# Six transformer layers on 8 cores: mean-free residual, one-instruction variance, one-instruction leaky slope

## The diff under test

The residual `z` is kept free of its row mean. On chip, the row means of the output weights `wo`, `w2` and of the bias `bo` are taken off them (`center_outputs`), and stand in a 129th column, so that column 129 of `z` gathers the mean, which the last layer's end adds back. The centring of layer 0's weights runs on VectorE in the second ternary feed-forward, that of layer l+1 in layer l, behind `ln_turned`. The variance is then one tensor_tensor_reduce of `z` with itself, and the separate subtraction of the mean goes. The keys' sums come from two products with a column of ones instead of ScalarE's accumulator, with the reciprocal taken from PSUM. The leaky slope is one ScalarE instruction (Prelu) from PSUM. In the host's packing the weights get the spare column. Some semaphores of other phases are merged into counted ones (`c_made`, `d_made`), with the same waits.

```diff
@@ -57,7 +57,9 @@
 WC = 4 * P + 2 * P + 25
 WD = 2 * FF + 2 * NE + NF * P
 WD64 = P + FF + P
-WE = 4 * P + FF + NF * P + P
+WE = 3 * P + FF
+OUTS, PM = 2 + NF, P + 1
+WE += OUTS * PM
 def x_sum_after(key, tile):
...
@@ -148,10 +151,10 @@
         def e_weights(l):
             a = w_e[:, l, :]
-            four = [a[:, i * P:(i + 1) * P] for i in range(4)]
-            w1 = a[:, 4 * P:4 * P + FF]
-            w2 = a[:, 4 * P + FF:4 * P + FF + NF * P].rearrange("p (c f) -> p c f", f=P)
-            return four, w1, w2, a[:, 4 * P + FF + NF * P:]
+            three = [a[:, i * P:(i + 1) * P] for i in range(3)]
+            w1 = a[:, 3 * P:3 * P + FF]
+            outs = a[:, 3 * P + FF:].rearrange("p (k f) -> p k f", f=PM)
+            return three, w1, outs
...
@@ -818,6 +823,10 @@
                     pe.wait_ge(S(f"e_k{t}"), l + 1)
                     last = mm(o[:, 0:P], e_v[:, t, :], e_k[:, t, :], t == 0, t == T - 1)
                 last.then_inc(S("e_c_mm"), 1)
+                o = claim(pe, ("e_ks", l), "e_krec", l + 1)
+                for t in range(T):
+                    last = mm(o[:, 0:1], e_k[:, t, :], ones[:, 0:1], t == 0, t == T - 1)
+                last.then_inc(S("e_ks_mm"), 1)
                 def q_turn(t):
                     o = claim(pe, ("e_qT", l, t), f"e_qT{t}", l + 1)
...
@@ -825,8 +834,9 @@
                     pe.transpose(o[:, 0:P], e_qe[:, t, :], ident[:, :]).then_inc(S("e_qT_mm"), 1)
                 o = claim(pe, ("e_m", l), "e_m", l + 1)
+                pe.wait_ge(S("e_out"), l + 1)
                 pe.wait_ge(S("e_ctx"), l + 1)
-                mm(o[:, 0:P], e_ctx[:, :], wo).then_inc(S("e_m_mm"), 1)
+                mm(o[:, 0:PM], e_ctx[:, :], wo).then_inc(S("e_m_mm"), 1)
                 for t in range(T):
                     q_turn(t)
                 sums = [claim(pe, ("e_y", l, t), "z_sum", 2 * T * l + t + 1) for t in range(T)]
...
@@ -834,7 +844,7 @@
                 pe.wait_ge(S("e_m"), l + 1)
                 for t in range(T):
                     pe.wait_ge(S(f"e_qT{t}"), l + 1)
-                    mm(sums[t][:, 0:P], e_qT[:, tile_cols(t)], e_m[:, :]).then_inc(S("e_y_mm"), 1)
+                    mm(sums[t][:, 0:PM], e_qT[:, tile_cols(t)], e_m[:, :]).then_inc(S("e_y_mm"), 1)
                 ln_transpose(u + 1)
                 hidden = [claim(pe, ("e_u", l, c), "e_h", NF * l + c + 1) for c in range(NF)]
...
@@ -844,7 +854,7 @@
                 order = [(c, t) for c in range(NF - 2) for t in range(T)]
                 for c, t in order + [(c, t) for t in range(T) for c in range(NF - 2, NF)]:
                     pe.wait_ge(S("e_h"), NF * l + c + 1)
-                    last = mm(y[t][:, 0:P], e_h[:, c, tile_cols(t)], w2[:, c, :], c == 0, c == NF - 1)
+                    last = mm(y[t][:, 0:PM], e_h[:, c, tile_cols(t)], w2[:, c, :], c == 0, c == NF - 1)
                     if c == NF - 1:
                         last.then_inc(S("e_d_mm"), 1)
...
@@ -899,43 +909,36 @@
             def sum_and_stats(u, add):
-                def after(count):
-                    dve.wait_ge(S("dve_own"), count)
-
-                def aggregate(t):
-                    return marked(dve.bn_aggr(mv[:, t, :], st[:, t, :]))
-
-                def stats(t):
+                def squares(t):
                     dve.wait_ge(S("z_sum"), T * (u - LN_OF["E"] - 1) + t + 1)
-                    return marked(dve.bn_stats(st[:, t, :], z[:, t, :]))
-
-                def variance(t):
-                    dve.tensor_scalar(var_eps[:, 0, t:t + 1], mv[:, t, 1:2], LN_EPS, None, ALU.add)\
-                        .then_inc(S("ln_var"), 1)
+                    dve.tensor_tensor_reduce(zz[:, t, :], z[:, t, 0:P], z[:, t, 0:P], 1.0 / P, LN_EPS, ALU.mult, ALU.add,
+                                             var_eps[:, 0, t:t + 1]).then_inc(S("ln_var"), 1)
                 add(0)
-                stats_0 = stats(0)
-                add(1)
-                after(stats_0)
-                aggr_0 = aggregate(0)
-                stats_1 = stats(1)
-                after(aggr_0)
-                variance(0)
-                after(stats_1)
-                aggr_1 = aggregate(1)
-                dve.tensor_scalar(xn[:, 0, :], z[:, 0, :], mv[:, 0, 0:1], None, ALU.subtract)
-                after(aggr_1)
-                variance(1)
-                return marked(dve.tensor_scalar(xn[:, 1, :], z[:, 1, :], mv[:, 1, 0:1], None, ALU.subtract))
-
-            def tiled_apply(u, centered):
-                dve.wait_ge(S("dve_own"), centered)
+                if (u - LN_OF["E"]) % 2:
+                    add(1)
+                    squares(0)
+                else:
+                    squares(0)
+                    add(1)
+                squares(1)
+
+            def tiled_apply(u):
                 for t in range(T):
                     dve.wait_ge(S("ln_rs"), rstd_count(u) - T + t + 1)
-                    dve.tensor_scalar(xn[:, t, :], xn[:, t, :], rstd[:, t:t + 1], None, ALU.mult).then_inc(S("ln_xn"), 1)
+                    dve.tensor_scalar(xn[:, t, :], z[:, t, 0:P], rstd[:, t:t + 1], None, ALU.mult).then_inc(S("ln_xn"), 1)
+
+            def center_outputs(l):
+
+                _, _, outs = e_weights(l)
+                dve.wait_ge(S(f"e_in{E_LOAD_OF[l]}"), 16)
+                link(dve.tensor_reduce(e_rows[:, :], outs[:, :, 0:P], X, ALU.add))
+                link(dve.tensor_scalar(outs[:, :, P], e_rows[:, :], 1.0 / P, None, ALU.mult))
+                tt(outs[:, :, 0:P], outs[:, :, 0:P], outs[:, :, P:].to_broadcast([P, OUTS, P]), ALU.subtract)\
+                    .then_inc(S("e_out"), 1)
             def normalise(t, src, dst, scale):
-                return dve.tensor_scalar(dst[:, t, :], src[:, t, :], mv[:, t, 0:1], scale[:, t:t + 1],
+                return dve.tensor_scalar(dst[:, t, 0:P], src[:, t, :], mv[:, t, 0:1], scale[:, t:t + 1],
                                          ALU.subtract, ALU.mult)
             def ln_apply(u, src, scale):
...
@@ -1037,6 +1040,8 @@
                 ln_turned(u)
                 if n == 0:
                     ternary(1)
+                else:
+                    center_outputs(0)
                 for pair in range(NF // 2):
                     for i in range(2):
                         c = 2 * pair + i
...
@@ -1347,10 +1352,7 @@
                 for t in range(T):
                     dve.wait_ge(S("e_qexp"), T * l + t + 1)
                     last = dve.tensor_reduce(e_qm[:, 1, t, :], heads(e_qe[:, t, :]), X, ALU.add)
-                summed = marked(last)
-                dve.wait_ge(S("e_kexp"), l + 1)
-                dve.reciprocal(e_ks[:, 1:2], e_ks[:, 0:1]).then_inc(S("e_krec"), 1)
-                dve.wait_ge(S("dve_own"), summed)
+                link(last)
                 link(dve.reciprocal(e_qm[:, 2, :, :], e_qm[:, 1, :, :]))
                 def q_over_sum(t):
...
@@ -1361,8 +1363,10 @@
                 dve.wait_ge(S("constants"), MADE["bd16"])
                 tt(e_ctx[:, :], bank(("e_c", l))[:, 0:P], bd16[:, :, :].rearrange("p h d -> p (h d)"), ALU.mult)\
                     .then_inc(S("e_ctx"), 1)
-                for t in range(T):
-                    q_over_sum(t)
+                q_over_sum(0)
+                dve.wait_ge(S("e_ks_mm"), l + 1)
+                dve.reciprocal(e_krec[:, :], bank(("e_ks", l))[:, 0:1]).then_inc(S("e_krec"), 1)
+                q_over_sum(1)
                 t = 0
                 dve.wait_ge(S("e_qT_mm"), T * l + t + 1)
                 dve.tensor_copy(e_qT[:, tile_cols(t)], bank(("e_qT", l, t))[:, 0:P]).then_inc(S(f"e_qT{t}"), 1)
...
@@ -1370,27 +1374,27 @@
                 def add(products, count):
                     def add_tile(t):
                         dve.wait_ge(S(count), T * l + t + 1)
-                        tt(z[:, t, :], bank((products, l, t))[:, 0:P], z[:, t, :], ALU.add).then_inc(S("z_sum"), 1)
+                        tt(z[:, t, :], bank((products, l, t))[:, 0:PM], z[:, t, :], ALU.add).then_inc(S("z_sum"), 1)
                     return add_tile
                 dve.wait_ge(S("e_zb"), l + 1)
-                tiled_apply(u + 1, sum_and_stats(u + 1, add("e_y", "e_y_mm")))
+                sum_and_stats(u + 1, add("e_y", "e_y_mm"))
+                tiled_apply(u + 1)
                 ln_turned(u + 1, col(2), col(3))
-                for c in range(NF):
-
-                    dve.wait_ge(S("e_u_mm"), NF * l + c + 1)
-                    dve.wait_ge(S("e_hs"), NF * l + c + 1)
-                    tt(e_h[:, c, :], bank(("e_u", l, c))[:, 0:SEQ], e_h[:, c, :], ALU.max).then_inc(S("e_h"), 1)
+                if l + 1 < DEPTH:
+                    center_outputs(l + 1)
                 add = add("e_d", "e_d_mm")
                 if l + 1 < DEPTH:
-                    return sum_and_stats(u + 2, add)
-                for t in range(T):
-                    add(t)
+                    sum_and_stats(u + 2, add)
+                else:
+                    for t in range(T):
+                        add(t)
```

(83 more changed lines are left out.)

## The program it belongs to

```python
def _L1_attn_b_ref(x, ln1_w, ln1_b, wq, wk, wv, wo, bo, ln2_w, ln2_b, w1, w2):
    def _layernorm(x, w, b):
        m = jnp.mean(x, axis=-1, keepdims=True)
        v = jnp.mean(jnp.square(x - m), axis=-1, keepdims=True)
        return (x - m) * jax.lax.rsqrt(v + LN_EPS) * w + b

    def _linear_attn(q, k, v):
        q = jax.nn.softmax(q, axis=-1)
        k = jax.nn.softmax(k, axis=-2)
        context = jnp.einsum('bhnd,bhne->bhde', k, v)
        return jnp.einsum('bhnd,bhde->bhne', q, context)
    for i in range(DEPTH):
        xn = _layernorm(x, ln1_w[i], ln1_b[i])
        ...
        attn = _linear_attn(q, k, v)
        ...
        x = attn @ wo[i] + bo[i] + x
        xn = _layernorm(x, ln2_w[i], ln2_b[i])
        hdn = xn @ w1[i]
        hdn = jnp.where(hdn >= 0, hdn, LEAKY_SLOPE * hdn)
        x = hdn @ w2[i] + x
    return x
```

## The kernel as it stood

| what | value |
|---|---|
| time, two runs | 217.83 and 223.64 us, median 220.74 |
| the profiled execution's own time | 217.86 us |
| its span, slowest core (core 1) | 216.1 us (all cores 212.3 to 216.1) |
| granted TensorE clock, by core | 0.973 to 1.000 |
| TensorE matmul busy | 186.1 us (86%) |
| VectorE busy | 141.6 us (65%), 522 instructions |
| ScalarE busy | 91.4 us (42%), 238 instructions; 7 table loads, mean 1283 ns |
| GpSimd busy | 55.9 us (26%) |
| chain that ended last | PE 50%, DVE 25%, issue 9%, ACT 8%, POOL 5%, DMA 2% |

### One profiled run, no edit

How to read it: one execution, slowest core, us unless ns; L and a number is a source line. 1 busy time by engine, 2 the same in 40 slices (tenths; PEclk the granted TensorE clock), 3 DMA queues, 4 the chain that set the end, 5 groups by cost and what they waited for, 6 DMA issues and landing times.

```text
span 216.1 us, 3855 instructions; the slowest of 8 cores (212.3 to 216.1 us)
## 1 busy us (share of the span) xinstructions
PE 186.1 (86%) x1341; PEld 157.5 (73%) x1341; DVE 141.6 (65%) x522; ACT 91.4 (42%) x238; POOL 55.9 (26%) x100
## 2 busy tenths in 40 slices
PE   6787999899898999999877977977967978978994
PEld 5676967798776777788756856956946957857893
DVE  2358559985646987556867567566666665765685
ACT  2341407722524999847531331331231231242671
POOL 3407321503531863102131031031021111111120
PEclk9998899999999999999999999999999999999998
DMA  4999992000000000000000000000000000000000
GB/s 71 318 280 315 348 350 89 2 3 2 0 3 0 0 0 3 5 0 0 3 0 0 0 5 0 0 0 5 0 0 3 2 0 0 3 0 0 2 3 24
DMA packets 1859, 9.92 MB, mean 46 GB/s; under 512 B 224, under 2 KB 880, under 8 KB 1456
## 3 DMA queue, kind: packets, MB, share of 16 engines
q1 hardware_dynamic: 1840, 9.67, 14.4%
HBM read 9.54 MB, written 0.13 MB: 45 GB/s over the span
## 4 chain that ended last, share of the span: by engine, by line
PE 50%; DVE 25%; issue 9%; ACT 8%; POOL 5%; DMA 2%; DVEq 0%; SPq 0%; POOLq 0%
PE ps L329 42%; POOL rstd L1723 3%; PE ps L342 3%; DVE st L910 3%; DVE z L879 3%; ACT xnT L1418 2%; DVE turns L879 2%; DVE d_comb L1281 2%; ACT e_kTe L1620 2%; DMA x<-in_x 2%; DVE xn L935 2%; DVE xn L938 1%; DVE e_km L1333 1%; DVE b_kmax L1083 1%; DVE values L879 1%
## 5 line engine op out<-in xcount | busy, mean ns | idle before, releaser
L329 PE MATMUL ps<-ident 128*128 128x128 f32 x328 | 45.0, 287 | 2.2 <-POOL ident L1665 1.6
L329 PEld LDWEIGHTS ps<-ident 128*128 128x128 f32 x328 | 41.8, 201 | 3.4 <-POOL ident L1665 1.6
L1723 POOL TENSOR_TENSOR rstd<-var_eps,neg_half 128x1 f32<-128x1 f32 (+1 forms) x26 | 14.5, 577 | 89.0 <-DVE var_eps L913 67.4
L1418 ACT ACTIVATE xnT<-ps,w_c 128x128 f32<-128x128 f32 x12 | 5.5, 458 | 40.4 <-PE ps L342 40.4
L342 PE MATMUL ps<-ident,xn 128*128 128x128 f32 x34 | 10.5, 319 | 10.9 <-DVE xn L935 7.3
L329 PE MATMUL ps<-xnT,w_e 128*128 128x128 f32 x120 | 17.1, 287 | 1.9 <-ACT xnT L1418 0.3
L329 PEld LDWEIGHTS ps<-xnT,w_e 128*128 128x128 f32 x120 | 14.7, 191 | 4.3 <-issue 3.8
L342 PEld LDWEIGHTS ps<-ident,xn 128*128 128x128 f32 x34 | 4.7, 142 | 16.4 <-DVE xn L935 7.2
L879 DVE TENSOR_TENSOR probs<-ps,probs 128x256 f32<-128x256 f32 x24 | 9.1, 421 | 6.9 <-ACT probs L1640 6.7
L879 DVE TENSOR_TENSOR z<-ps,z 128x128 f32<-128x128 f32 x24 | 6.8, 283 | 8.3 <-PE ps L329 8.3
L329 PE MATMUL ps<-w_e,probs 128*128 128x128 f32 x96 | 12.1, 280 | 0.0
(11 more groups left out here) (267 smaller groups left out, 442.6 us busy)
## 6 DMA issues: line engine op xcount, KB each, us to landing
w_e<-in_w_e SPq DMA_DIRECT2D x1, 2496.0 KB, 28.1
w_b<-in_w_b SPq DMA_DIRECT2D x1, 2112.0 KB, 13.2
w_e<-in_w_e SPq DMA_DIRECT2D x1, 1664.0 KB, 22.1
w_e<-in_w_e SPq DMA_DIRECT2D x1, 832.0 KB, 17.0
w_d<-in_w_d SPq DMA_DIRECT2D x1, 776.0 KB, 14.9
w_f<-in_w_f SPq DMA_DIRECT2D x1, 512.0 KB, 5.8
w_c<-in_w_c SPq DMA_DIRECT2D x1, 396.5 KB, 12.9
w_a<-in_w_a SPq DMA_DIRECT2D x1, 192.0 KB, 4.4
```

What stands on the lines that cost most here:

```text
L329: return pe.matmul(o, lhsT, rhs, start=start, stop=stop, skip_group_check=True)
L1418: last = act.activation(xnT[:, 0:P], o, ACT.Identity, bias=b_col, scale=w_col)
L1723: return pool.tensor_tensor(o, a, half, ALU.pow)
```

## A guess before measuring

It took a serial relay between engines to bound the twelve norms, and gapless TensorE the feed-forward halves. Norms 4.35 plus attention 0.6 less centring 0.9 made 4.05 us, from 217.8 to 213.7 us, range 210.5 to 217.5.

## On the chip

The kernel now needs 3.2% less time.

| | before | after |
|---|---|---|
| median time | 218.19 us (10 runs) | 211.54 us (12 runs) |
| ratio, with 95% interval | | 0.9682 (0.9654 to 0.9710) |
| span of the profiled execution | 216.1 us | 209.4 us |
| VectorE busy, instructions | 141.6 us, 522 | 136.3 us, 472 |
| ScalarE busy, instructions | 91.4 us, 238 | 91.1 us, 232 |

The kernel became 3.2% faster; of 217.8 us that is 6.9 us, by the interval 6.3 to 7.5. Some executions of either kernel take some per cent longer, at a lower granted clock on one die; the medians count them, the ratio and the microseconds worked out from it leave them out.

What follows compares the result with a forecast made beforehand.

Steps and rivals of the forecast that it cites:

- this relay: In the twelve norms of six layers, a serial relay of VectorE, GpSimd, VectorE and TensorE was said to bound the kernel.
- norm behind attention, six: Norm after attention in six layers: one reduction replaces the statistics, GpSimd starts some 0.35 us sooner; 2.1 us in all.
- norm behind the feed-forward part, five: Norm after the feed-forward part, five times: GpSimd starts 0.5 us sooner, taken as 0.45; 2.25 us in all.
- slope: Leaky slope in the feed-forward part: ScalarE's instruction stays as long, VectorE's maximum goes, TensorE never waited there; worth nothing.
- keys' sums: Attention: accumulator read of 0.19 us goes, one-column products about fit TensorE's wait, later reciprocal gives back part; 0.1 us each layer, 0.6 in all.
- first centring: First centring of output weights, some 2 us of VectorE ahead of back-to-back squares, pushes a serial tail by about 0.9 us.
- The second addition ahead of the reduction: Norm after attention: the reduction stands behind the second addition, at a cost of 0.2 us.
- The discount for the fillers: Norm after the feed-forward part: fillers leave TensorE only 0.30 us of wait for tile 0, so 0.45 instead of 0.5 us.
- The price of the reduction: Variance in the norms: one reduction priced like the statistics' 0.29 us plus 0.1 for its result.
- The way to the other side: Slope function lacks Exp's table: two 1.28 us loads per layer, 11 us exposed, 225 us; slower by over 2% got 0.09.

## Looking back

### Why the kernel became faster, and why by more than predicted

The main cause is the one-instruction variance, which the mean-free residual allows: statistics, aggregate and epsilon of tile 0, with the second tile's instructions between them, took 0.94 us until GpSimd could start, and the reduction with its accumulator read takes 0.37. With only the variance put back to three instructions the kernel took 217.59 us against 211.54, a ratio to the kernel before of 0.999 (0.997 to 1.001). In its trace each of six stretches from attention's addition to the feed-forward part's is 0.50 us longer, and each of five from there to the maximum of the next layer's keys 0.54 us: 5.7 us of the 6.9.

The prediction named this relay (VectorE's statistics, GpSimd's power, VectorE's scaling, TensorE's turn) and its sign, and its range (210.5 to 217.5 us) held the time. Its sum was 4.05 us, however, where 6.9 were measured (6.3 to 7.5), and the outcome, faster by over 2%, was not the one it held likeliest: it gave that 0.42 and a change within 2% 0.49. Term by term, from the trace of core 1:

| term | predicted | measured |
|---|---|---|
| norm behind attention, six | 2.1 us | 6 x 0.55 = 3.3 us |
| norm behind the feed-forward part, five | 2.25 us | 5 x 0.54 = 2.7 us |
| slope | 0 | 6 x 0.21 = 1.26 us |
| keys' sums | 0.6 us | 6 x 0.09 - 0.13 = 0.4 us |
| first centring | -0.9 us | -0.87 us |
| sum | 4.05 us | 6.8 us |

- **The slope was taken as worth nothing.** This step was wrong. ScalarE's 0.01 times the product and VectorE's maximum became one ScalarE instruction, and the prediction read TensorE in the feed-forward half as one without a gap, since the timeline joins its instructions into long rows. The weight loads' idle time on the page showed 0.8 us in six layers, 0.13 in each: the first product of the second half waited for VectorE's maximum, which ended about 0.1 us ahead of it. With the slope alone in one instruction that idle time was 0.0, the stretch from attention's addition to the feed-forward part's fell from 6.86 to 6.65 us, and the kernel took 0.9965 (0.9946 to 0.9983) of the time before. The idle time understates the wait: weight loads that do not wait overlap by 0.08 us (0.19 us each, one every 0.11), and a wait costs that too. From the first load of the first half to the first of the second it was 2.00 us and became 1.78, which is all of the 0.21.
- **The second addition ahead of the reduction was sized at 0.2 us.** Behind attention both tiles' additions stand ahead of the first reduction. That costs 0.08 us: the two additions take 0.49 us together, and the reduction begins 0.41 us behind the first one's start, where the statistics began at 0.33. They stand back to back with no wait between them. GpSimd so starts 0.49 us sooner, not 0.35. A further 0.08 us lies between GpSimd's start and the scaling, 0.59 us instead of 0.67. It does not come from the reduction, as it is there with the variance in three instructions too (0.58 us); there too the mean is no longer subtracted.
- **The discount for the fillers was unneeded.** The prediction took 0.45 for a gain of 0.5 behind the feed-forward part, since the filler products ahead of the turn leave tile 0 only 0.30 us. By its own prices the gain was 0.56 (0.95 less 0.29 and 0.1), and the stretch became 0.54 us shorter. They do hold it up, but tile 1 decides, which goes on only after GpSimd's second power. With two fillers less the turn of tile 0 came 0.17 us sooner and the stretch stayed at 3.59 us.
- **The price of the reduction was right.** The prediction took 0.29 plus 0.1, and the rows show 0.28 and 0.08 us. By the Trainium skill, page "VectorE: DVE Perf Modes", section "Two Vector instructions with no wait between them", an operation that also writes out its accumulator is two instructions, the main one and an accumulator read; the trace agrees, on VectorE with 0.28 and 0.08 us.
- **The keys' sums were right in size, for another reason.** The prediction took 0.1 us in a layer: the accumulator's read of 0.19 us, of which the later reciprocal gives back part. With the accumulator back the stretch from the keys' maximum to attention's addition was 0.09 us longer in each layer, 4.75 us for 4.66. But the read runs for half of its time while the exponential ahead of it still does, and puts off what follows by 0.09 us; from the context's product on it is 1.61 us either way, so the reciprocal's later place gives nothing back. That the two agree is luck.
- **The first centring cost what was said.** Some 2 us of VectorE ahead of its row of squares moved all that comes behind by 0.87 us; with this centring left out the kernel took 209.96 us.
- **The way to the other side did not come.** It was that the new slope function would need a table of its own, with two loads in each layer, 11 us in all. Table loads stayed at 7 with the new slope function. By the Trainium skill, page "ScalarE activation tables: per-element evaluation and per-set limits", section "What a function is on this engine", two functions in one set need no switch, and two in different sets are one load of 1283 ns apart. The 7 loads, of 1283 ns here, show the first for this function beside Exp.

The subtraction of the mean, in itself, is worth little: with the variance in three instructions but no subtraction, the stretch from attention's addition to the feed-forward part's was 6.60 us, against 6.65 with the subtraction and the same slope, and the one from there to the next keys' maximum 4.13 us either way. It ran while GpSimd worked. What the mean-free residual gives is that the sum of squares is the variance.

What stays open: single layers whose stretch from the keys' maximum to attention's addition is 0.08 to 0.36 us longer. The kernel before and the one with the accumulator back have none, the others one or two; with two fillers less it is the third layer on core 3 (0.15 us) and the second on core 1 (0.08 us). The chain of waits calls part of it "issue". Transfers of instructions do not settle it: the profile of the kernel after has two within its longer layer (between 145.5 and 146.26 us), with the variance back there is none in the longer one (128.24 to 133.25 us). Nothing here tells the cause.

### What to carry to other kernels

In a relay between engines, count the time from the producer's first instruction to the consumer's start, with all that stands in between on the producer's engine: here such a hop became 0.57 us shorter, and the stretches with it 0.50 and 0.54 us, eleven times. Work that ran while another engine had the baton (the subtraction of the mean) was nearly free, and taking it away gave 0.05 us at most. Before TensorE is called gapless, read the idle time of its weight loads by group, and the time from load to load, since long joined rows hid a wait of 0.13 us here that cost 0.21; and put one-time preparation where its engine truly idles, as 2 us of it ahead of a full row of squares cost 0.87.

### What the runs showed of the hardware

- Two additions of 129 columns from PSUM, one behind the other with no wait, took 0.49 us together, where one takes 0.29: the second one adds 0.20.
- 129 columns instead of 128 cost TensorE nothing that shows: the feed-forward part's second products took 275 ns each on average, and 275 ns with 128 columns in the kernel before with the slope alone.
- Four product instructions with one column took 0.51 us, their four weight loads 0.53 us; four with 128 columns took 0.68 us, their loads 0.52 us. So few columns made the products no cheaper than their loads.
- VectorE's accumulator read takes 0.08 us, ScalarE's 0.19 us. The latter starts 0.37 us into an exponential of 0.47 us, so that it puts off what follows by 0.09 us.
- TensorE's weight loads of 128x128 in fp32 take 0.19 us each and follow each other every 0.11 us when none waits; a wait that shows as 0.13 us of idle time costs 0.21 us.
